# Four neighbouring columns per partition of the transposed chunk, instead of two

**Profiler page.** How to read it: one execution, slowest core, us unless ns; L and a number is a source line. 1 busy time by engine, 2 the same in 40 slices (tenths; PEclk the granted TensorE clock), 3 DMA queues, 4 the chain that set the end, 5 groups by cost and what they waited for, 6 DMA issues and landing times.

```text
span 725.7 us, 18744 instructions
## 1 busy us (share of the span) xinstructions
PE 558.8 (77%) x8848; PEld 220.2 (30%) x8848; DVE 593.2 (82%) x408; ACT 76.9 (11%) x149; POOL 44.9 (6%) x50
## 2 busy tenths in 40 slices
PE   1087768898788888886879897785888988778884
PEld 0032222333234333322324232232333433222373
DVE  0688778899888998987878999886889899887972
ACT  1011001111020111110121111011121100111110
POOL 5000100000000000040000000040000000030002
PEclk9998989989899999998999999897998999999887
DMA  9999999999999999999999999999999999999900
GB/s 327 380 408 397 394 409 408 407 408 408 406 405 401 408 400 408 405 403 407 407 410 402 406 402 407 406 383 411 408 408 405 403 406 401 403 410 399 405 21 31
DMA packets 70108, 278.02 MB, mean 383 GB/s; under 512 B 1424, under 2 KB 2448, under 8 KB 70032
## 3 DMA queue, kind: packets, MB, share of 16 engines
q1 hardware_dynamic: 66704, 268.70, 93.3%
q0 software_dynamic: 2128, 7.34, 2.9%
q10 hardware_dynamic: 1200, 0.79, 0.4%
HBM read 274.73 MB, written 2.10 MB: 381 GB/s over the span
## 4 chain that ended last, share of the span: by engine, by line
DMA 69%; DVE 11%; issue 9%; PE 9%; POOL 1%; ACT 0%; POOLq 0%; DVEq 0%; SPq 0%
DMA adj_in<-adj 69%; DVE adj_t L211 10%; PE acc L310 8%; PE spread L337 1%; PE spread L302 0%; ACT sums L178 0%; POOLq L60 0%; POOL rstd L407 0%; DVEq L208 0%; DVE stats L263 0%; POOL h L440 0%; POOL h L436 0%; DVE h L257 0%; DVE h L286 0%; DVE mean_var L266 0%
## 5 line engine op out<-in xcount | busy, mean ns | idle before, releaser
L211 DVE STREAM_TRANSPOSE adj_t<-adj_in 128x2048 f32<-128x2048 f32 x256 | 569.4, 2281 | 101.4 <-DMA adj_in<-adj 84.3
L310 PE MATMUL acc<-adj_t,x_rep 32*64 32x512 f32 (+1 forms) x8448 | 506.7, 628 | 140.6 <-DVE adj_t L211 140.6
L310 PEld LDWEIGHTS acc<-adj_t,x_rep 32*64 32x64 f32 x8448 | 191.3, 144 | 450.6 <-issue 264.9
L167 ACT ACTIVATE x_rep<-spread 128x512 f32<-128x512 f32 x128 | 66.1, 603 | 595.6 <-PE spread L302 595.6
L302 PE MATMUL spread<-x_drop,sel 32*128 32x512 f32 x256 | 37.4, 655 | 15.0 <-DVE x_drop L199 15.0
L390 POOL TENSOR_TENSOR rstd<-var_eps,neg_half 128x16 f32<-128x16 f32 x3 | 8.8, 2932 | 534.2 <-DVE var_eps L233 534.2
L302 PEld LDWEIGHTS spread<-x_drop,sel 32*128 32x128 f32 x256 | 10.2, 186 | 40.1 <-issue 25.2
L199 DVE SCALAR_TENSOR_TENSOR x_drop<-x_drop,sums 128x512 f32<-128x512 f32 x8 | 5.2, 655 | 14.2 <-DMA x_drop<-u 14.2
L337 PE MATMUL spread<-fold,sums 128*128 128x64 f32 x112 | 14.0, 284 | 2.2 <-ACT sums L178 2.2
L337 PEld LDWEIGHTS spread<-fold,sums 128*128 128x128 f32 x112 | 13.4, 199 | 5.1 <-ACT sums L178 2.6
L257 DVE SCALAR_TENSOR_TENSOR h<-spread,h 128x256 f32<-128x256 f32 (+1 forms) x3 | 1.5, 514 | 12.6 <-PE spread L378 11.7
(11 more groups left out here) (24 smaller groups left out, 23.2 us busy)
## 6 DMA issues: line engine op xcount, KB each, us to landing
adj_in<-adj SPq DMA_DIRECT2D x64, 4096.0 KB, 18.9
h<-x POOLq DMA_DIRECT2D x4, 512.0 KB, 8.2
sums<-x POOLq DMA_DIRECT2D x7, 256.0 KB, 7.1
x_drop<-u POOLq DMA_DIRECT2D x7, 256.0 KB, 7.9
out<-h POOLq DMA_DIRECT2D x3, 512.0 KB, 8.6
sums<-x ACTq DMA_DIRECT2D x1, 256.0 KB, 2.7
x_drop<-u ACTq DMA_DIRECT2D x1, 256.0 KB, 13.0
out<-h ACTq DMA_DIRECT2D x1, 256.0 KB, 2.1
```

The lines of the kernel that those rows point to most:

```text
L167: nc.scalar.activation(x_rep[:, s % 2, q, :], spread[q][:, :], COPY).then_inc(spread_copied, 1)
L211: nc.vector.transpose(dst[:, i], src[:, q // E, q % E]).then_inc(turned, 1)
L310: return nc.tensor.matmul(acc[r][half * D:(half + 1) * D, cols], x_rep[part, (g * C + c) % 2, kq, col:col + D], adj_t[part, q, k * COLS:(k ...
```

**Old kernel.**

| what | value |
|---|---|
| time, median of 3 runs | 728.13 us (727.96 to 729.58) |
| profiled execution: its time / its span | 727.52 us / 725.7 us |
| busy: PE / PEld / DVE / ACT / POOL | 558.8 / 220.2 / 593.2 / 76.9 / 44.9 us |
| granted TensorE clock, mean | 0.911 |
| HBM read, written | 274.73 MB, 2.10 MB |
| mean rate over the span | 381 GB/s |

**Task.**

```python
# x: (8192, 64) f32, adj: (8192, 8192) f32, u: (8192, 64) f32
keep = (u >= 0.1)
x_drop = x * keep / (1.0 - 0.1)
x = layernorm(x + adj @ x_drop, axis=-1)     # eps 1e-5
```

**Change tried.** E, the number of neighbouring columns of adj (rows of x) that share a partition, goes from 2 to 4. x and u are read in runs of 4 x 64 x 4 = 1024 bytes on a partition instead of 512, with CW = 2 runs for each partition and chunk instead of 4. The 512 columns that a transpose does not take from one half (a) of the chunk any more lie over all of it: a transpose reads every fourth column (a stride of 16 bytes) instead of every second column of one half (8 bytes). The counts and sizes of transposes and matmuls stay (2048 elements on a partition, 8 blocks a quarter), as do the waits, and each product finds its rows of x at another offset.

```diff
-    E = 2
+    E = 4
-    BLOCKS = KC // (2 * B * E)
+    BLOCKS = KC // (B * E)
     CW = KC // (P * E)
...
             def turn(n, q, i):
-                src = adj_in[:, slot, :, :].rearrange("p n (a k s e) -> p a e n k s", k=BLOCKS, s=B, e=E)
+                src = adj_in[:, slot, :, :].rearrange("p n (k s e) -> p e n k s", s=B, e=E)
                 dst = adj_t[:, q, :].rearrange("p (k i n r) -> p i n k r", k=BLOCKS, i=HALVES, n=TH, r=B)
-                nc.vector.transpose(dst[:, i], src[:, q // E, q % E]).then_inc(turned, 1)
+                nc.vector.transpose(dst[:, i], src[:, q]).then_inc(turned, 1)
...
             def product(g, c, q, k, r, cols, start, stop):
-                w, kq = divmod(q // E * BLOCKS + k, Q)
-                col = (w * E + q % E) * D
+                w, kq = divmod(k, Q)
+                col = (w * E + q) * D
```

More of the change, by code:

```diff
@@ L46, in build @@
     LC = CHUNKS - 1
-    assert COLS == 512 and PIECE == 512 and SPAN == 2 * 512 and HALVES == 2 and TH == RE and BLOCKS == 2 * Q
+    assert COLS == 512 and PIECE == 512 and SPAN == 2 * 512 and HALVES == 2 and TH == RE and BLOCKS == 2 * Q and E == Q
     adj_v = adj.rearrange("(g i p e) k -> g i p e k", i=HALVES, p=P, e=RE)
```

**Effect.** New time over old: 1.392, so slower.

| | before | after |
|---|---|---|
| time, median of 4 runs each | 728.65 us (727.96 to 729.58) | 1014.38 us (1013.70 to 1015.31) |
| ratio, with its 95% interval | | 1.392 (1.390 to 1.395) |
| span of the profiled execution | 725.7 us | 1013.4 us |
| DVE busy | 593.2 us (82%) | 985.0 us (97%) |
| PE busy | 558.8 us (77%) | 588.9 us (58%) |

The account below looks back on a forecast made before the run. Transfers bound the kernel before, VectorE would after: 1,126 us of transposes, 24 us of other work, about 20 us before and some 20 us behind them sum to 1,190 us. Range 723 to 1,210 us.

Parts of the forecast that it names:

- The bound moves: VectorE takes over from transfers as the bound; below about 2.6 us each, transposes would still fit beside the transfers.
- The price of an element alone in its 16 bytes: In VectorE's transposes: such an element costs about twice as much, 4.4 us a transpose, 1,126 us for 256.
- The rest of the sum: Besides transposes: 24 us of VectorE's other work, about 20 us before its start, some 20 us after the last transpose.
- The gain in transfers: Loading x and u in longer runs saves at most about 2.5 us, likely 1 to 2; vanishes if VectorE bounds.
- The strongest way to the other side: The 16-byte stride costs nothing, transposes stay at 2.28 us, the kernel ends at 726.5 us; faster was given 0.22.

**Why the prediction was right, and where its sum was off.**

**The cause.** The kernel went from 728.65 to 1014.38 us because VectorE's transposes read adj at a stride of 16 bytes instead of 8, and each then takes 3.78 us instead of 2.22 us of VectorE's time; 256 of them are 397 us more. With nothing but that stride changed in the kernel before, it took 1014.11 us, and with the stride alone put back in the kernel after, 725.41 us.

**The bound moves: right.** The prediction said that transfers bound the kernel before and that VectorE would take over if a transpose cost over about 2.6 us. VectorE went from 82% busy to 97%, while the DMA engines in a middle stretch went from full to 0.69. With a stride of 12 bytes in one group of rows, where a transpose costs 2.87 us, VectorE was busy 138.6 of 140 us and the rate already fell from 405 to 367 GB/s. The 286 us of loss are less than the 397 us added. The waits of 101.4 us ahead of the transposes fell to 9.3 us, and the stretch behind the last transpose fell from 23.4 to 16.2 us, as TensorE had less left to do. The remaining 10 us lie in an earlier start and in VectorE's other work, more of which overlaps the transposes.

**The price of an element alone in its 16 bytes: right in kind, too dear in size.** This is the term that missed. The prediction held it likelier than not that such an element costs about twice as much, and doubled the transpose to 4.4 us, 1,126 us for all. Measured were 3.78 us, 966.6 us for all, a factor of 1.70 and 159 us less than forecast. The prediction took 2.281 us for a transpose, the recorded mean of one, beside 569 us for all 256; 569.4/256 is 2.224 us, and its double is 4.45 us, so this reading is not what made the price too high.

Two kernels that gave each group of rows a stride of its own show how the price grows. 4 and 8 bytes cost the same (2.23 us), 12 bytes 2.87, 16 bytes 3.82, 20 bytes 3.83 and 32 bytes 3.76. So the price goes with how many reads share their 16 bytes with another, and from 16 to 32 bytes not with distance. Counted by lines of 16 bytes, 12 bytes (1536 lines for the 2048 reads) and 16 bytes (2048 lines) both come to 1.87 ns a line. By that estimate 8 bytes would need only 1.9 us, which the 2.23 us that a transpose takes at 4 bytes hides, and that would be why 16 bytes costs 3.82 over 2.23 and not double. The estimate was made after the measurements, no run was made to test it, and 64 bytes (3.54 us) does not fit it. The Trainium skill, page "SBUF — State Buffer", in its specifications and in the note on cachelines under "Door 1: The DMA port swizzle", has lines of 16 bytes and at least two hits in a line for full bandwidth: the traces agree at 8 bytes (two reads in a line, free) and at 16 (one, 1.70 times). The same note goes on that one may stride 4 fp32 for free, which is these 16 bytes; here the measurement decides against that.

**The rest of the sum: small misses the same way.** From the first transpose at 19.4 us (forecast 20) to the end of the last at 997.2 us are 977.9 us, of which 966.6 are transposes, so the other work between them took 11 us and not 24: the 24 us counted all of VectorE's other instructions, some of which come before the first transpose or after the last, and the rest partly hides in the overlap of neighbouring instructions. After the last transpose came 16.2 us, and 20 were forecast. Together: 1,190 less 159, 13, 4 and 1 is the 1013 us of the span.

**How much the number says.** The forecast was 1,190 us in a range of 723 to 1,210, which held a kernel that becomes faster as well as this one. So it says little that 1014 us lies in it: some 460 us of loss were forecast, and 286 us came. What the runs bear out is the mechanism: the prediction's own sum with 3.776 us a transpose gives 1,031 us, within 2% of the measured time.

**The gain in transfers: right that it vanishes, and measured alone.** The prediction took at most 2.5 us, 1 to 2 likely, from the difference in rate between the DMA queue of adj and the one that carries nearly all of x and u. With the longer runs but the old stride the kernel took 725.41 against 727.72 us (ratio 0.9964, 0.9951 to 0.9978), 2.3 us. The queue itself took 1.5 us less (2.7% of 723.2 us against 2.9% of 725.7), inside the likely range; what makes up the other 0.8 us was not traced. The bound of 2.5 us is in part luck: it sets the whole queue of 7.34 MB to adj's rate, but only half of these bytes are x and u in longer runs, and their first chunk comes by another queue. Under a VectorE that is never idle between its first and last transpose none of the gain can be seen at the end. The strongest way to the other side that the prediction named, a stride that costs nothing and a time of 726.5 us, was this half of the change without the other.

**Ruled out.** Contention with incoming data: the last six transposes took 3.80 us each at a DMA share of 0.01. TensorE's lower clock (0.824 against 0.911): TensorE's matmuls waited 403 us for transposes, and VectorE waited for nothing between the first data and its last transpose. The new layout of x and u: with it and the old stride the kernel lost nothing (725.41 us). Open: whether the price is one of lines, as the estimate above has it, and why 64 bytes came a little cheaper (3.54 us).

**What to carry to other kernels.**

Before a layout trades longer DMA runs for a wider stride in an engine's reads, price the stride first: the runs act on a few MB once (2.3 us here), and the stride on every element that the engine reads (397 us of VectorE here). Keep at least two float32 reads in each 16 bytes, and if an untried stride is in doubt, a kernel with another stride in each stretch gives the prices in one run. Know the slack of the engine behind the bound too: VectorE was busy 155 of 180 us here, room for some 15%, and the stride asked for 70%.

**What the runs showed of the hardware.**

- VectorE's 32 x 32 transpose of float32, 2048 elements on a partition, in a row of them: 2.23 us at source strides of 4 and 8 bytes, 2.87 at 12, 3.77 to 3.82 at 16, 3.83 at 20, 3.76 at 32, 3.54 at 64. In the kernel that held 12 and 16 bytes side by side, that is 1.87 ns for each line of 16 bytes that is touched, an estimate from these two figures.
- The recorded duration of one transpose moved from 4.07 to 4.37 us between two kernels whose busy time in a row was 3.78 and 3.80 us. Where an engine never idles, busy time over count is the cost.
- Reads from HBM in runs of 1024 bytes instead of 512: for 4 MB of x and u in all, 2.3 us of a kernel that is bound by transfers (725.41 against 727.72 us).
